# Which of the scan's three waits rides on the scan instruction

## The chip, the cores and the metric

One core of a Trainium2 chip runs the whole program. The metric is the device time of one execution in microseconds. The kernel before took 4498.1 us (median of three runs, 4490.55 to 4500.0).

## The reference

The input x is 16 images of 48 channels and 64 x 64 pixels, f32. Two layers follow one another, each a mixer and a small feed-forward net, both with a residual:

- layer 0: a channel norm, then a routed expert (depthwise 3x3 convolution, GELU, 1x1 convolution); then a net 48 -> 192 -> 48 whose operands are rounded to fp8 and whose sums to fp16.
- layer 1: a channel norm, a mask by the likeness to the centre pixel, a two-dimensional DCT, a layer norm, and four Mamba blocks, one for each 32 x 32 quadrant; the inverse DCT; then a net as in layer 0.

The Mamba block is where the change lies. For 96 inner channels d, 16 states s and 1024 positions t it computes

```
dA[t,d,s]  = exp(delta[t,d] * A[d,s])
dBu[t,d,s] = delta[t,d] * B[t,s] * xi[t,d]
h[t]       = dA[t] * h[t-1] + dBu[t]
y[t,d]     = sum over s of h[t,d,s] * C[t,s]
```

and then `out = (y + xi * D) * silu(z)` through a last projection.

## The kernel before

Of the kernel before, what the change touches and what calls it, by code (L numbers as in the profile page):

```python
# [72 lines left out]
def program(nc, a):  # L73
# [6 lines left out]
    def sem(name):  # L80
        return ctx.enter_context(nc.semaphore(name))

    with ctx:
# [120 lines left out]
        def two(b, rows=128):  # L204

            return ps[0:rows, b:b + 2, :].rearrange("p b n -> p (b n)")
# [70 lines left out]
        bu_ready = sem("bu_ready")  # L277
# [29 lines left out]
        def ps_before(s):  # L307
            return sum(SIZE[t] for t in range(s))
# [21 lines left out]
        def flat(t):  # L330
            return t.rearrange("p g r -> p (g r)")
# [10 lines left out]
        def stream_parts(first, last):  # L342

            if first:
                return ("ffn0",) * NCH + ("norm",) * NCH
            if last:
                return ("ffn1",) * NCH
            return ("ffn1",) * NCH + ("ffn0",) * NCH + ("norm",) * NCH
# [11 lines left out]
        def turned_out(c):  # L360
            return ps_before(T_OUT) + c + 1 + NG // 2 * (c >= NG // 2)
# [4 lines left out]
        def scan_stage(prep, first, step, conv, last, early=lambda slot, v: None):  # L366

            for slot in range(G):
                early(slot, 0)
                prep(slot, 0)  # L370
            first()
            for v in range(UNITS):
                for m in range(G):
                    if v + 1 < UNITS:
                        early(m, v + 1)
                    step(v, m)
                    conv(m, v)
                    if v + 1 < UNITS:
                        prep(m, v + 1)
            last()  # L380
# [769 lines left out]
        def _(dve):  # L1150
# [207 lines left out]
            def rest(p, last, linked):  # L1358

                base[0], steps[0] = p * CHAIN + 1 + PROLOGUE, linked  # L1360

                def prep(slot, v):

                    V = p * UNITS + v
                    if slot == DVE_DELTA:
                        dve.wait_ge(soft_act, V * 6 + 6)
                        dve.tensor_tensor(delta, delta, soft, ALU.add).then_inc(delta_ready, 1)  # L1367

                def step(v, m):

                    V = p * UNITS + v
                    n = V * G + m
                    if m == 0:
                        dve.wait_ge(b_ready, 2 * V + 2)
                    driven = two(2 + 2 * (m % 2))
                    dve.wait_ge(ubc_ready, n + 1)
                    dve.tensor_tensor(driven, driven, bmat[:, v % 2, :], ALU.mult).then_inc(bu_ready, 1)  # L1377
                    dve.wait_ge(da_ready, n + 1)
                    if v or m >= HSS:
                        dve.wait_ge(y_acc, V * GPB + (m - HSS) // TRIO + 1)  # L1380
                    dve.wait_ge(bu_ready, n + 1)
                    dve.tensor_tensor_scan(hs[:, m % HSS, :], da[:, m % DAS, :], driven, 0.0,  # L1382
                                           ALU.mult, ALU.add).then_inc(h_ready, 1)

                scan_stage(prep, lambda: None, step, lambda slot, v: None, lambda: None)

                for c in range(NG):
                    dve.wait_ge(pix_ps, p * PS_PAIR + turned_out(c))
                    part = flat(xd[:])[:, c * GB * R:(c + 1) * GB * R]  # L1390
                    dve.tensor_tensor(part, part, ps[:, BACK_BANK[c], 0:GB * R], ALU.add).then_inc(pix_dve, 1)

                if not last:
                    dve.wait_ge(x_back, (p + 1) * 16)
                for c in range(NG):
                    dve.wait_ge(pix_ps, p * PS_PAIR + ps_before(C_INVW) + c + 1)
                    part = x[:, c * 512:(c + 1) * 512]
                    dve.tensor_tensor(part, part, ps[0:R, c, :], ALU.add).then_inc(pix_dve, 1)
                stream(p * LN_PAIR + LN_FIRST, p * 2 * NCH + NCH, stream_parts(False, last), 2 * (p + 2), p + 1)
                assert last or steps[0] == CHAIN, steps  # L1400
# [223 lines left out]
```

## Time and profile before

| | |
|---|---|
| median of three runs | 4498.1 us (4490.55 to 4500.0) |
| profiled execution, span | 4505.8 us |
| PE busy | 4031.6 us, 89% |
| DVE busy | 3451.9 us, 77% |
| ACT / POOL busy | 2957.6 us / 2451.6 us |
| product L1377 | 768 x 1212 ns, 930.5 us |
| scan L1382 | 768 x 2287 ns, 1756.2 us |

The page gives no time of the profiled execution but its span; it is 7.7 us above the median of the runs. DVE is VectorE, PE TensorE, PEld its weight loads, ACT ScalarE, POOL GpSimd; "DVEq" is VectorE's sequencer. The busy shares are over stages with different limits: the eight scan stages take 354 to 365 us each, the stretches between them some 184 us.

### The profile page before, as it was taken

The page shows a single profiled execution, that of the slowest core. Times are in us where ns is not written, and L with a number is a line of the kernel's source. Part 1 is how long each engine was busy: PE and PEld are TensorE (multiplying, and loading weights), DVE is VectorE, ACT ScalarE, POOL GpSimd, SP SyncE. Part 2 cuts the span into 40 slices and gives each one's busy share as a digit, 9 for nine tenths or more (in the row PEclk, how much of TensorE's full clock was granted, in tenths as well). Part 3 has the DMA queues.
Part 4 walks back from the last instruction along what each step waited for, and adds up shares of the span by engine and source line. Part 5 has one row for each costly group of instructions (what it writes and reads, how often), then busy time and mean ns, then how long its engine had stood idle before and what let it go on. Part 6 is the DMA issues. An engine that isn't in the chain of part 4 may idle for free.

```text
span 4505.8 us, 48952 instructions
## 1 busy us (share of the span) xinstructions
PE 4031.6 (89%) x14264; PEld 1468.1 (33%) x14264; DVE 3451.9 (77%) x3053; ACT 2957.6 (66%) x3620; POOL 2451.6 (54%) x1116
## 2 busy tenths in 40 slices
PE   6889987999879998799987999889997999878997
PEld 2332234222342224322243223422234222342223
DVE  1469966799659996599965997769966799658996
ACT  2577747677577766677576775777747676575664
POOL 0147742577417773177722776247742577416773
PEclk9989999899989999899998999989989899887888
DMA  1157751677317762377524775257741677306661
GB/s 42 44 127 187 174 120 52 157 173 184 92 52 185 186 169 68 85 190 172 146 73 117 172 186 129 63 133 187 172 116 46 165 171 178 95 18 163 161 157 45
DMA packets 166935, 580.11 MB, mean 129 GB/s; under 512 B 22573, under 2 KB 23321, under 8 KB 163065
## 3 DMA queue, kind: packets, MB, share of 16 engines
q1 hardware_dynamic: 152280, 538.67, 49.3%
q10 hardware_dynamic: 14336, 37.76, 2.8%
q8 instruction: 132, 2.16, 0.2%
q14 instruction: 187, 1.52, 0.1%
HBM read 467.12 MB, written 71.48 MB: 120 GB/s over the span
## 4 chain that ended last, share of the span: by engine, by line
PE 56%; DVE 17%; issue 12%; ACT 10%; DMA 3%; POOL 1%; SPq 0%; DVEq 0%; ACTq 0%; POOLq 0%
PE ps L740 12%; PE ps L759 7%; PE ps L805 7%; DVE arena L1382 7%; DVE ps L1377 6%; PE ps L694 5%; PE ps L612 3%; PE ps L552 3%; PE ps L768 2%; PE ps L718 2%; PE ps L751 2%; ACT arena L903 2%; PE ps L726 2%; PE ps L702 2%; ACT arena L885 2%
## 5 line engine op out<-in xcount | busy, mean ns | idle before, releaser
L1464 POOL TENSOR_TENSOR arena<-arena 128x1024 f32<-128x1024 f32 x768 | 1855.3, 2422 | 749.4 <-DVE arena L1382 748.7
L1382 DVE TENSOR_TENSOR_SCAN arena<-arena,ps 128x1024 f32<-128x1024 f32 x768 | 1756.2, 2287 | 100.1 <-ACT arena L1073 4.3
L1073 ACT ACTIVATE arena<-arena,a_all 128x1024 f32<-128x1024 f32 x768 | 873.1, 1141 | 353.8 <-DVE arena L1382 240.2
L1377 DVE TENSOR_TENSOR ps<-ps,arena 128x1024 f32<-128x1024 f32 x768 | 930.5, 1212 | 149.3 <-PE ps L742 148.7
L740 PE MATMUL ps<-arena,spread 32*128 32x512 f32 x1536 | 896.0, 671 | 90.1 <-DVE arena L1382 61.7
L742 PE MATMUL ps<-arena,spread 32*128 32x512 f32 x1536 | 881.7, 672 | 0.0
L759 PE MATMUL ps<-arena,gather 128*32 128x512 f32 x3072 | 548.9, 660 | 6.7 <-POOL arena L1464 5.6
L805 PE MATMUL ps<-x 96*96 96x512 f32 x1008 | 505.6, 620 | 0.0
L740 PEld LDWEIGHTS ps<-arena,spread 32*128 32x128 f32 x1536 | 234.1, 191 | 726.2 <-issue 436.2
L694 PE MATMUL ps<-arena,w_in 96*96 96x512 f32 x512 | 294.3, 727 | 38.6 <-DMA arena<-xq 38.6
L1427 POOL TENSOR_TENSOR x<-x,arena 96x512 f32<-96x512 f32 x64 | 113.8, 1779 | 370.0 <-DVE arena L1246 370.0
L1038 ACT ACTIVATE arena<-ps 128x512 f32<-128x512 f32 x128 | 76.4, 597 | 307.1 <-PE ps L726 307.1
L805 PEld LDWEIGHTS ps<-x 96*96 96x96 f32 x1008 | 144.6, 164 | 337.4 <-issue 337.4
L552 PE MATMUL ps<-arena,average 96*96 96x512 f32 x400 | 220.5, 633 | 31.0 <-ACT arena L896 30.6
L860 ACT ACT_TABLE_LOAD x178 | 228.4, 1283 | 23.6 <-DMA wo<-in_wo 20.4
L1454 POOL TENSOR_TENSOR arena<-arena 96x1024 f32<-96x1024 f32 x64 | 150.9, 2357 | 169.3 <-DVE arena L1367 169.3
L759 PEld LDWEIGHTS ps<-arena,gather 128*32 128x32 f32 x3072 | 108.3, 116 | 398.1 <-issue 313.2
L885 ACT ACTIVATE arena<-ps,eps 96x512 f32<-96x512 f32 x200 | 136.4, 682 | 141.7 <-PE ps L552 141.7
L742 PEld LDWEIGHTS ps<-arena,spread 32*128 32x128 f32 x1536 | 228.8, 191 | 0.0
L1367 DVE TENSOR_TENSOR arena<-arena 96x1024 f32<-96x1024 f32 x64 | 76.7, 1199 | 191.5 <-ACT arena L1059 191.5
L1444 POOL MEMSET arena<- 96x6 f32 x8 | 0.8, 102 | 394.6 <-ACT xq L989 394.6
L1215 DVE TENSOR_TENSOR arena<-ps,arena 96x512 fp8e5<-96x512 f32 x128 | 86.8, 678 | 130.0 <-ACT arena L890 130.0
(154 smaller groups left out, 5635.4 us busy)
## 6 DMA issues: line engine op xcount, KB each, us to landing
arena<-dl SPq DMA_DIRECT2D x768, 512.0 KB, 5.4
dl<-arena ACTq DMA_DIRECT2D x64, 384.0 KB, 5.4
x<-pn SPq DMA_DIRECT2D x56, 247.5 KB, 5.2
arena<-in_x SPq DMA_DIRECT2D x9, 1536.0 KB, 14.9
arena<-xq SPq DMA_DIRECT2D x64, 192.0 KB, 6.8
arena<-arena ACTq DMA_DIRECT2D x64, 192.0 KB, 4.9
out<-x SPq DMA_DIRECT2D x64, 192.0 KB, 2.1
arena<-xq SPq DMA_DIRECT2D x64, 191.8 KB, 5.5
```

The costliest lines, as they stand in the source:

```text
L552: pe.matmul(ps[0:R, LN_DEPTH + j % LN_DEPTH, :], average[:], sq[:, j % LN_DEPTH, :], start=True, stop=True).then_inc(averaged, 1)
L694: mm = pe.matmul(ps[0:DI, 6 + c, :], w_in[:, q, j, :], xs[:, i, c * 512 + 2 * j:c * 512 + 2 * j + 512], start=(j == 0), stop=(j == 1))
L740: pe.matmul(ps[:, bank, :], spread[rows[0], r, :], u[rows[0], i, 0:512], start=True, stop=True)
L742: pe.matmul(ps[:, bank + 1, :], spread[rows[1], r, :], u_low[rows[1], i, :], start=True, stop=True).then_inc(ubc_ready, 1)
L759: mm = pe.matmul(ps[b * BLK:(b + 1) * BLK, c, :], gather[:, r, :], hs[:, (r * TRIO + b) % HSS, c * 512:(c + 1) * 512], start=False, stop=( ...
L805: mm = pe.matmul(ps[0:R, 7, :], diag[:, k, :], taps_of(win[:, v % 2], k), start=(k == 0), stop=(k == TAPS - 1), skip_group_check=True)
L860: exp_table = lambda: act.preload_act_table_set("natural_log_exp_and_others")
L885: act.activation(lnv[:, k, :], ps[0:R, LN_DEPTH + k, :], ACT.Ln, bias=eps[0:R, e:e + 1]).then_inc(logged, 1)
L1073: act.activation(da[:, m % DAS, :], dbc[:, m % DBC, :], ACT.Exp, scale=a_all[:, v // 2, m:m + 1]).then_inc(da_ready, 1)
L1377: dve.tensor_tensor(driven, driven, bmat[:, v % 2, :], ALU.mult).then_inc(bu_ready, 1)
L1382: dve.tensor_tensor_scan(hs[:, m % HSS, :], da[:, m % DAS, :], driven, 0.0, ALU.mult, ALU.add).then_inc(h_ready, 1)
L1464: pool.tensor_tensor(product, product, cmat[:, v % 2, :], ALU.mult).then_inc(pr_ready, 1)
```

## The change

The product's wait is stated in front of the other two. Nothing else is changed.

```
                     dve.tensor_tensor(driven, driven, bmat[:, v % 2, :], ALU.mult).then_inc(bu_ready, 1)
+                    dve.wait_ge(bu_ready, n + 1)
                     dve.wait_ge(da_ready, n + 1)
                     if v or m >= HSS:
                         dve.wait_ge(y_acc, V * GPB + (m - HSS) // TRIO + 1)
-                    dve.wait_ge(bu_ready, n + 1)
                     dve.tensor_tensor_scan(hs[:, m % HSS, :], da[:, m % DAS, :], driven, 0.0,
                                            ALU.mult, ALU.add).then_inc(h_ready, 1)
```

## Rows read from the trace of the kernel before

**Rows 1.** The page: span, busy time, chain that ended last by engine and by line.
```profile
span 4505.8 us, 48952 instructions
PE 4031.6 (89%) x14264; PEld 1468.1 (33%) x14264; DVE 3451.9 (77%) x3053; ACT 2957.6 (66%) x3620; POOL 2451.6 (54%) x1116
PE ps L740 12%; PE ps L759 7%; PE ps L805 7%; DVE arena L1382 7%; DVE ps L1377 6%; PE ps L694 5%; PE ps L612 3%; PE ps L552 3%; PE ps L768 2%; PE ps L718 2%; PE ps L751 2%; ACT arena L903 2%; PE ps L726 2%; PE ps L702 2%; ACT arena L885 2%
```

**Rows 2.** Windows: stretch, its us, busy time by engine, granted clock, DMA share, GB/s.
```profile
core 0: us, PE busy (x) PEld busy (x) DVE busy (x) ACT busy (x) POOL busy (x), PEclk, DMA share, GB/s
812.90:1173.10 360.20, 349.98 (x1133) 100.58 (x1132) 335.86 (x198) 245.03 (x265) 270.24 (x116) 0.96 0.69 168
1357.70:1712.10 354.40, 344.38 (x1132) 99.14 (x1130) 335.49 (x198) 245.07 (x265) 270.29 (x116) 0.97 0.71 170
...
4069.00:4432.30 363.30, 323.80 (x973) 84.54 (x972) 335.63 (x198) 215.71 (x234) 261.74 (x109) 0.83 0.63 154
...
1000.00:1076.00 76.00, 75.96 (x258) 22.36 (x254) 71.84 (x43) 55.56 (x64) 60.99 (x27) 1.00 0.71 170
```

**Rows 3.** Groups by line on DVE, whole span: busy us, mean ns, idle before.
```profile
L1382 DVE TENSOR_TENSOR_SCAN arena<-arena,ps 128x1024 f32<-128x1024 f32 x768 | 1756.2, 2287 | 100.1 <-ACT arena L1073 4.3 <-DVE ps L1377 0.5
L1226 DVE TENSOR_REDUCE chunk_sums<-arena 96x1 f32<-96x512 f32 x72 | 49.1, 682 | 2.5
```

**Rows 4.** Chain of waits, 1076 to 1082 us: start, us, what.
```profile
1076.49 1.24 DVE ps L1377
1077.73 0.03 issue
1077.76 0.05 DVEq L1381
1077.81 0.04 issue
1077.86 0.06 DVE arena L1382
```

**Rows 5.** DVE's sequencer instructions of L1381 and L1380: ns min/median/max.
```profile
L1381 DVEq EVENT_SEMAPHORE  x768: 21/50/50, 274.5 to 4429.9; - x192
L1380 DVEq ALU_OP  x90: 40/40/40, 307.5 to 3324.3; - x90
L1380 DVEq FUSED_REGOPS  x48: 46/46/46, 295.1 to 3286.8; - x48
```

**Rows 6.** Timeline of DVE, scan stage, first unit: start, us, instruction.
```profile
292.72 1.21 DVE L1377 TENSOR_TENSOR ps<-ps,arena 128x1024 f32<-128x1024 f32 x1
294.03 2.29 DVE L1382 TENSOR_TENSOR_SCAN arena<-arena,ps 128x1024 f32<-128x1024 f32 x1
```

**Rows 7.** Timeline of DVE around L1336, in the loop and in the first pair.
```profile
749.66 0.23 DVE L1333 TENSOR_TENSOR st<-st,nrm 128x64 f32<-128x64 f32 x1
750.01 0.23 DVE L1336 TENSOR_TENSOR nrm<-nrm 128x66 f32<-128x66 f32 x1
...
212.04 0.22 DVE L1333 TENSOR_TENSOR st<-st,nrm 128x64 f32<-128x64 f32 x1
212.30 0.23 DVE L1336 TENSOR_TENSOR nrm<-nrm 128x66 f32<-128x66 f32 x1
```

**Rows 8.** Who waited for whom, whole span: us, times, longest.
```profile
DVE ps L1377 <- PE ps L742: 148.7, 96, 8.6
...
PE ps L740 <- DVE arena L1382: 61.7, 60, 2.9
```

**Rows 9.** Chain of waits by line, 1000 to 1076.4 us.
```profile
by line: PE ps L740 28.8%; PE ps L805 19.8%; PE ps L759 17.0%; PE ps L702 4.9%; PE ps L751 4.9%; PE ps L710 4.9%; PE ps L768 4.9%; PE ps L694 4.7%; PE ps L726 4.5%; PE ps L718 4.5%; PE ps L811 1.3%; PE ps L742 0.4%; issue 0.1%
```

**Rows 10.** Chain of waits in the last unit of the second pair.
```profile
1129.02 1.24 DVE ps L1377
...
1151.75 1.24 DVE ps L1377
...
1155.29 1.22 DVE ps L1377
...
1170.73 0.04 issue
1170.78 2.30 DVE arena L1382
1173.07 0.07 issue
1173.14 2.37 POOL arena L1464
```

**Rows 11.** Last pair's scan stage, 4069 to 4432.3 us: chain by line; PE's and DVE's waits.
```profile
by line: DVE arena L1382 33.4%; DVE ps L1377 11.8%; PE ps L740 11.6%; PE ps L759 8.9%; PE ps L694 8.7%; ACT arena L1073 6.5%; PE ps L751 3.4%; issue 3.3%; PE ps L710 2.2%; PE ps L726 1.9%; PE ps L702 1.6%; PE ps L718 1.5%; ACT arena L1057 1
...
L740 PE MATMUL ps<-arena,spread 32*128 32x512 f32 x189 | 118.9, 717 | 26.3 <-DVE arena L1382 26.1
```

More of the change, by code:

```diff
@@ L1377, in step @@
                     dve.tensor_tensor(driven, driven, bmat[:, v % 2, :], ALU.mult).then_inc(bu_ready, 1)
+                    dve.wait_ge(bu_ready, n + 1)
                     dve.wait_ge(da_ready, n + 1)
@@ L1380, in step @@
                         dve.wait_ge(y_acc, V * GPB + (m - HSS) // TRIO + 1)
-                    dve.wait_ge(bu_ready, n + 1)
                     dve.tensor_tensor_scan(hs[:, m % HSS, :], da[:, m % DAS, :], driven, 0.0,
```

## Prediction

> **What bounds the kernel now.** I read the page first, then the windows of the scan stages, then DVE's groups by line, then the waits, and last the chain of waits in single stretches. On the page PE is 89% busy and DVE 77%, and the chain that ended last goes mostly through PE; the product L1377 has 6% of it [rows 1]. The windows show that in a scan stage both are near full: of 360.2 us PE is busy 350.0 and DVE 335.9 [rows 2]. Who leads changes inside the stage. From 1000 to 1076 us the chain is PE alone, with no line of DVE in it [rows 9], and PE is busy 75.96 of 76.00 us [rows 2], while DVE is behind PE by a small slack only. In the last unit, where TensorE has no next unit to prepare, DVE leads: the chain goes from product to product and leaves the stage through the last scan and GpSimd's product after it [rows 10]. The last pair has no convolution for TensorE (973 matmul rows against 1133 [rows 2]); there the scan has 33.4% and the product 11.8% of the chain, and PE waits 26.1 us for scans [rows 11]. Over the whole span PE waited 61.7 us for scans in 60 places, and DVE 148.7 us for PE in 96 [rows 8]: the two hand the lead to each other.
>
> **What the wait costs now.** Between product and scan DVE is idle, 100.1 us over 768 steps; less the 4.3 us that ScalarE ended, that is 95.8 / 768 = 125 ns a step [rows 3]. The chain of waits takes one such gap apart: 0.03 us after the product, 0.05 us of EVENT_SEMAPHORE at L1381, 0.04 us to the scan's start, 0.12 us in all [rows 4]. The semaphore instruction lasts 50 ns at most and 21 ns at least [rows 5]; the short one is that with a single wait, where the scan starts 1.31 us after the product's start [rows 6]. With the product's 1.21 us that leaves 0.10 us. Balancing 582 long gaps a, and 186 short ones of 0.10 us, against 95.8 us gives a = (95.8 - 18.6) / 582 = 0.133 us.
>
> **What it costs when it rides.** L1226 reads what the DVE instruction in front of it wrote and waits for it by a wait on itself: 2.5 us idle over 72, or 35 ns [rows 3]. That is the nearest row: a long instruction, the same engine, the same kind of wait. So a step of the 582 saves 0.133 - 0.035 = 0.098 us, and one of the 48 without `y_acc` saves 0.10 - 0.035 = 0.065 us. `da_ready` and `y_acc` then stand in the semaphore instruction, which the sequencer does while the product runs for 1.21 us; the cover is gone only if dA is late, and ScalarE ended the idle time before a scan for 4.3 us in all [rows 3]. Even doubled this is small.
>
> **The 138 steps with a register operation.** Here the change does not do what its words say. [...] The sequencer then waits for the product, does 40 or 46 ns of register work [rows 5], and passes the scan. The nearest row is L1336, whose own wait rides on a register operation in the loop: it starts 750.01 - 749.66 - 0.23 = 0.12 us after the end of L1333; in the first pair, where the value is a constant, 212.30 - 212.04 - 0.22 = 0.04 us [rows 7]. So these steps go from 0.10 to 0.12 us, 0.02 us worse. Bounds for them: -0.065 us if the wait were put on the scan after all, +0.04 us if another semaphore instruction stood behind.
>
> Sum over DVE's own time: 582 x 0.098 + 48 x 0.065 - 138 x 0.02 = 57.0 + 3.1 - 2.8 = 57.3 us, 75 ns a step on average. This is DVE's time, not the kernel's.
>
> [...]
>
> **What of it reaches the end.**
> - Last pair. All values are constants, 0.098 us a step. The product has 11.8% of 363.3 us on the chain, 42.9 us or 35 products of 1.22 us [rows 11]; each is followed by its gap: 35 x 0.098 = 3.4 us.
> - Last unit of the seven other pairs. Step 0 is on the chain (1129.02 us), and from 1151.75 to 1170.78 us DVE runs steps 6 to 11 one after another on it [rows 10]. That makes seven gaps, three of them (0, 6, 9) with a register operation and four without: 4 x 0.098 - 3 x 0.02 = 0.33 us, in six pairs 2.0 us; the seventh has constants, 7 x 0.098 = 0.7 us. Together 2.7 us.
> - The remaining places. The product's 6% of 4505.8 us are 270 us, or 221 products on the chain [rows 1]. Less 35 and 7 x 7 there are 137, at 75 ns 10.3 us. They lie before or between stretches in which PE leads without a gap [rows 9]. There PE's own work is close behind and takes the lead as soon as DVE is quicker, and DVE then waits for PE a little longer instead. I take 4 us of the 10.3.
>
> Sum 3.4 + 2.7 + 4 = 10.1 us: 4505.8 becomes 4495.7 in the profiled span. The median of the runs is 7.7 us below that span, so the forecast is 4498.1 - 10 = 4488 us. The floor is 6 us (remaining places nothing), the ceiling 3.4 + 2.7 + 10.3 = 16.4 us. What is late next is PE: L740 waits then for its own predecessors, and the product L1377 waits more for PE than its 148.7 us.
>
> **Rivals.**
> [...]
> 2. The granted clock makes more of it. [...] All of PE's excess at full clock: 363.3 us would come down towards DVE's 335.6 us plus some 10 us of gaps, about -17 us. A third of it on top gives 4482 us.
> 3. The same mechanism on the other side, slower than before. Stages with the same work take 354.4 us at clock 0.97 and 360.2 us at 0.96 [rows 2]: which one it is hangs on how PE's gaps fall. If the moved gaps turn the short stages into long ones, each costs 5.8 us. Two of them eat the gain; four give 4498 - 10 + 23 = 4511 us. This decides from the second stage on.
> 4. The register steps are not as I say. With the wait on the scan there also: 138 x 0.085 = 11.7 us more of DVE's time, of which at the same share (10 of 57) 2 us arrive: 4486 us.
>
> **Chances.** My case (6 to 16 us less) 0.55; rival 1 0.22; rival 2 0.10; rival 3 0.07; rival 4 0.06. The likeliest time is 4488 us. The range of 8 in 10 is 4477 to 4499 us: it holds the floor, the ceiling, rival 1, rival 4 and half of rival 2. A measurement of this kernel tells about 0.2%, 9 us. My case splits at it: some 0.35 of its 0.55 lies beyond 9 us, the rest within, and with rivals 2 and 4 (0.16, nearly all beyond) faster has 0.51, the same 0.42 (0.20 of my case, rival 1), slower 0.07 (rival 3).
>
> **What would show it.** The idle time before L1382 falls from 100.1 to about 43 us (582 and 48 steps at 35 ns, 138 at 0.12 us, ScalarE's 4.3 us); gaps in steps 0, 6 and 9 of units 1 to 7 are 0.12 us in the first six pairs and 0.035 us in the last two. EVENT_SEMAPHORE is still there 768 times, but off the chain. The idle time of L1377 for PE rises from 148.7 us by the 47 us that don't arrive, to near 195. The last pair's stage shrinks by 3 us or more, the others by about 1. I am wrong if the gap does not fall to 35 ns, if the stages in which PE leads shrink as much as the last one, or if granted clocks of a stage differ by more than 0.02 and the time with them.

## Result, and the profile after

The changed kernel takes 4470.7 us (median of five runs, 4464.05 to 4477.27) against 4498.1 us; the ratio is 0.9942, 95% interval 0.9927 to 0.9957. Measured again on another occasion (ten runs beside fifteen) it was 0.9957, 0.9939 to 0.9975. So the change takes 26 us off by the first ratio and 19 by the second (their intervals reach from 11 to 33 us), two to two and a half times the 10 us forecast, and the first result lies below the range.

The page after shows it in two places: span and busy time, and the chain by line.

```profile
span 4462.2 us, 48952 instructions
PE 3996.7 (90%) x14264; PEld 1459.7 (33%) x14264; DVE 3457.6 (77%) x3053; ACT 2956.1 (66%) x3620; POOL 2451.5 (55%) x1116
...
PE ps L740 11%; PE ps L759 8%; PE ps L805 8%; DVE ps L1377 5%; PE ps L694 4%; DVE arena L1382 4%; PE ps L612 3%; PE ps L552 3%; POOL arena L1464 3%; PE ps L718 3%; PE ps L768 3%; PE ps L726 2%; ACT arena L903 2%; PE ps L751 2%; PE ps L710 2%
```

Against [rows 1] DVE is busy for 6 us more and PE for 34.9 us less, on exactly the same 14264 matmul rows. PE did no less work; it did it at a higher granted clock (mean 0.939 against 0.930). Part of this is which executions were profiled: that of before is the slowest of its five (4505.8 us), that of the changed kernel the fastest (4464.05 us). Over all runs of the two kernels the mean clocks are 0.9341 and 0.9363, 0.0022 apart and not 0.009. The higher clock is still a first sign that more arrived than DVE's saved time.

The groups by line on DVE, whole span (busy us, mean ns, idle before), answer to [rows 3], and the sequencer instructions of the line that now states the last wait to [rows 5]:

```profile
L1382 DVE TENSOR_TENSOR_SCAN arena<-arena,ps 128x1024 f32<-128x1024 f32 x768 | 1756.1, 2287 | 41.1 <-ACT arena L1073 2.0
L1377 DVE TENSOR_TENSOR ps<-ps,arena 128x1024 f32<-128x1024 f32 x768 | 931.9, 1213 | 168.7 <-PE ps L742 167.4
```

```profile
L1381 DVEq EVENT_SEMAPHORE  x582: 49/50/121, 301.5 to 4385.3; - x194
L1381 DVEq ALU_OP  x90: 40/40/40, 311.3 to 3304.7; - x90
L1381 DVEq FUSED_REGOPS  x48: 46/46/46, 298.9 to 3270.7; - x48
```

All 768 semaphore instructions are still there, 582 at L1381 with two waits (50 ns, median) and 186 at L1379 with one (21 ns). The idle time before the scan fell from 100.1 to 41.1 us; forecast was 43. The timeline of DVE shows three steps in a row, the first with the wait on the scan, the second with it on a register operation:

```profile
1150.67 1.21 DVE L1377 TENSOR_TENSOR ps<-ps,arena 128x1024 f32<-128x1024 f32 x1
1151.91 2.29 DVE L1382 TENSOR_TENSOR_SCAN arena<-arena,ps 128x1024 f32<-128x1024 f32 x1
1154.12 1.21 DVE L1377 TENSOR_TENSOR ps<-ps,arena 128x1024 f32<-128x1024 f32 x1
1155.44 2.29 DVE L1382 TENSOR_TENSOR_SCAN arena<-arena,ps 128x1024 f32<-128x1024 f32 x1
1157.65 1.21 DVE L1377 TENSOR_TENSOR ps<-ps,arena 128x1024 f32<-128x1024 f32 x1
1158.89 2.29 DVE L1382 TENSOR_TENSOR_SCAN arena<-arena,ps 128x1024 f32<-128x1024 f32 x1
```

The chain of waits takes the second and the third of these steps apart (start, us, what):

```profile
1154.12 1.22 DVE ps L1377
1155.33 0.03 issue
1155.36 0.04 DVEq L1381
1155.40 0.04 issue
1155.44 0.06 DVE arena L1382
1155.51 0.94 issue
1156.45 0.05 DVEq L1381
1156.50 1.15 issue
1157.65 1.22 DVE ps L1377
1158.87 0.02 issue
1158.89 0.05 DVE arena L1382
```

In the second step the register operation of L1381 (0.04 us) comes 0.03 us behind the product's end, and the scan 0.04 us behind it. In the third the semaphore instruction (0.05 us) is over 1.15 us before the product starts, and the scan starts 0.02 us after the product's end.

Product's start to scan's start is 1.24 us where the wait rides and 1.32 us where a register operation holds it, against 1.34 and 1.31 us before. So 59 us of idle time went, 56.7 us of it not ended by ScalarE, as forecast (57.3). What was wrong is how much of it arrives, and what it sets off.

Windows cut by unit tell where. A unit is cut at the start of its first scan, the last one ends with its last scan. "Loop pairs" are here the first seven pairs, which have the same work (the convolution included); the last pair is told apart. The columns are as in [rows 2]. Of the kernel before: units 1 to 6 of the first pair, the same of the seventh pair, the last unit of the first pair, and of the last pair units 1 to 6 and the last unit:

```profile
319.88:587.02 267.14, 265.32 (x886) 77.80 (x888) 253.14 (x150) 196.42 (x216) 210.70 (x91) 1.00 0.72 177
3566.58:3837.74 271.16, 268.48 (x886) 78.70 (x888) 253.28 (x151) 196.76 (x216) 210.58 (x91) 0.99 0.72 174
587.02:629.67 42.65, 36.84 (x116) 9.12 (x112) 39.91 (x23) 15.68 (x15) 29.34 (x13) 0.84 0.43 103
4116.75:4389.59 272.84, 250.25 (x768) 66.03 (x768) 253.27 (x150) 174.81 (x192) 202.20 (x85) 0.86 0.64 157
4389.59:4432.30 42.71, 32.36 (x92) 7.62 (x92) 39.97 (x23) 11.14 (x10) 29.32 (x13) 0.64 0.40 99
```

The same five stretches of the changed kernel:

```profile
322.13:588.32 266.19, 264.91 (x886) 77.85 (x888) 253.89 (x151) 196.30 (x216) 210.62 (x91) 1.00 0.73 177
3542.52:3808.62 266.10, 264.91 (x888) 77.93 (x888) 254.02 (x151) 196.38 (x217) 210.80 (x91) 1.00 0.72 177
588.32:628.83 40.51, 35.21 (x116) 8.74 (x112) 39.91 (x23) 15.64 (x15) 29.30 (x13) 0.87 0.45 109
...
4080.66:4350.48 269.82, 248.94 (x770) 65.77 (x768) 253.56 (x151) 174.13 (x193) 202.24 (x85) 0.87 0.64 159
4350.48:4390.67 40.19, 26.38 (x94) 6.09 (x92) 39.81 (x23) 11.32 (x11) 29.44 (x13) 0.79 0.42 105
```

Three things are to be seen. Units 1 to 6, where the granted clock is 1.00, go from 267.14 to 266.19 us. In the seventh pair of before they take 271.16 us at a clock of 0.99: 6.8 us at half of the full clock lie in it, and no pair of the changed kernel has such a stretch there. The last unit falls by 2.1 us in a pair of the loop and by 2.5 us in the last pair, more than its twelve steps of DVE (at most 12 x 0.098 = 1.2 us) can give, and its clock is higher.

The whole stage of the seventh pair, of the one kernel and then of the other:

```profile
3519.54:3884.60 365.06, 354.92 (x1133) 101.99 (x1132) 336.01 (x198) 245.23 (x265) 270.16 (x116) 0.94 0.69 166
```

```profile
3497.58:3850.77 353.19, 346.20 (x1133) 100.17 (x1132) 336.35 (x198) 244.73 (x265) 270.25 (x116) 0.97 0.70 171
```

It shrinks by 11.9 us, the last pair's by 6.1 (363.29 to 357.23 us). Two of the signs of being wrong that the prediction names have come: a stage in which PE leads shrinks as much as the last one, and a stage's granted clock moves by more than 0.02 and its time with it. The row of 0.94 was there before the change; the prediction's "0.96 and 0.97 in the others" passed over it.

### The profile page after: what moved, and what is told of

It is laid out like the page before. It is cut to its first block, busy times and chain, and to the rows that moved or that the text cites. A ratio compares the mean times of both kernels' runs of the same rounds, so it can differ in the third digit from the quotient of the medians.

```text
span 4462.2 us, 48952 instructions
## 1 busy us (share of the span) xinstructions
PE 3996.7 (90%) x14264; PEld 1459.7 (33%) x14264; DVE 3457.6 (77%) x3053; ACT 2956.1 (66%) x3620; POOL 2451.5 (55%) x1116
## 4 chain that ended last, share of the span: by engine, by line
PE 56%; DVE 13%; issue 13%; ACT 10%; POOL 4%; DMA 3%; SPq 0%; DVEq 0%; ACTq 0%; POOLq 0%
PE ps L740 11%; PE ps L759 8%; PE ps L805 8%; DVE ps L1377 5%; PE ps L694 4%; DVE arena L1382 4%; PE ps L612 3%; PE ps L552 3%; POOL arena L1464 3%; PE ps L718 3%; PE ps L768 3%; PE ps L726 2%; ACT arena L903 2%; PE ps L751 2%; PE ps L710 2%
## 5 line engine op out<-in xcount | busy, mean ns | idle before, releaser
L1382 DVE TENSOR_TENSOR_SCAN arena<-arena,ps 128x1024 f32<-128x1024 f32 x768 | 1756.1, 2287 | 41.1 <-ACT arena L1073 2.0
L740 PE MATMUL ps<-arena,spread 32*128 32x512 f32 x1536 | 888.6, 666 | 82.8 <-DVE arena L1382 56.7
L742 PE MATMUL ps<-arena,spread 32*128 32x512 f32 x1536 | 874.8, 667 | 0.0
L759 PE MATMUL ps<-arena,gather 128*32 128x512 f32 x3072 | 537.7, 648 | 7.4 <-POOL arena L1464 5.3
L742 PEld LDWEIGHTS ps<-arena,spread 32*128 32x128 f32 x1536 | 227.7, 189 | 0.0
```

Of the source, the lines that this page charges most:

```text
L740: pe.matmul(ps[:, bank, :], spread[rows[0], r, :], u[rows[0], i, 0:512], start=True, stop=True)
L742: pe.matmul(ps[:, bank + 1, :], spread[rows[1], r, :], u_low[rows[1], i, :], start=True, stop=True).then_inc(ubc_ready, 1)
L759: mm = pe.matmul(ps[b * BLK:(b + 1) * BLK, c, :], gather[:, r, :], hs[:, (r * TRIO + b) % HSS, c * 512:(c + 1) * 512], start=False, stop=( ...
```

## Experiments

Two theories were tested; "low-clock stretch" means a stretch in which TensorE's granted clock is half of full speed, as from 597.5 to 607.6 us in the last unit of the first pair of before, where the window shows 0.50 (from 3600 to 3640 us it shows 1.00). A: what arrives is DVE's own saved time on the chain, at an unchanged clock, 9 to 12 us. B: DVE's saving shortens the waits of TensorE for scans, and with them the low-clock stretches, so that the time falls by more than DVE saves. Ratios are to the kernel before on the same chip, with 95% intervals; that kernel's median was 4493.3 us beside the first four, 4496.5 beside the next four, 4503.2 beside the three after, 4493.6 beside the last.

### The change in the last unit alone, and everywhere else

```
+                    rides = v == UNITS - 1        # or: v < UNITS - 1
+                    if rides:
+                        dve.wait_ge(bu_ready, n + 1)
                     dve.wait_ge(da_ready, n + 1)
...
-                    dve.wait_ge(bu_ready, n + 1)
+                    if not rides:
+                        dve.wait_ge(bu_ready, n + 1)
```

> The product's wait is stated first in the last unit (12 of 96 steps) of each pair only; the other seven units are as before. Theory A (what arrives is DVE's own saved time, only where the chain runs through DVE, and TensorE's rate is unchanged): seven chain gaps in each of seven pairs plus a share of the last pair, 3 us less than before. [...]

Measured: 4488.85 us, ratio 0.9986 (0.9974 to 0.9999), some 6 us (0.4 to 12). A's 3 us are within it. B would bring here the 2.1 us by which this unit differs between the two kernels (42.65 and 40.51 us), in seven pairs 15 us, and that is not within it. The last unit takes 42.16 us in the first pair, not 40.5.

> The complement: the product's wait is stated first in units 0 to 6, the last unit as before. Theory A: 6 us less than before, two thirds of a whole of 9 to 10. Theory B: the rest of the 27 us after the last unit's share, 9 to 14 us less, and with it fewer low-clock stretches at the stages' start. If both parts together fall well short of 27 us, the parts need one another.

Measured: 4470.14 us, ratio 0.9943 (0.9923 to 0.9962), some 25 us. So B in its first form, with the gain in the last unit alone, is wrong, and A's 6 us too. The wait in the other seven units is enough for nearly the whole effect. The windows of the last unit of the first pair, first of the one kernel, then of the other:

```profile
588.00:630.16 42.16, 36.87 (x116) 9.04 (x112) 39.92 (x23) 15.65 (x15) 29.29 (x13) 0.84 0.43 105
```

```profile
586.15:629.62 43.47, 37.84 (x116) 9.36 (x112) 40.02 (x23) 15.67 (x15) 29.34 (x13) 0.80 0.41 101
```

Neither part alone gets this unit to 40.51 us; together they do. The low clock inside it differs (0.84, 0.80 and 0.87); that this hangs on when TensorE comes to the unit is argued, not tested. The second window is from a run of 4487.15 us, 17 us above that kernel's median, so the profile can't say where its 25 us lie.

### All 768 steps

```
+                    in_loop = not isinstance(p, int)
+                    if in_loop and (v or m >= HSS):
+                        dve.wait_ge(y_acc, V * GPB + (m - HSS) // TRIO + 1)
                     dve.wait_ge(ubc_ready, n + 1)
+                    if not in_loop and (v or m >= HSS):
+                        dve.wait_ge(y_acc, V * GPB + (m - HSS) // TRIO + 1)
                     dve.tensor_tensor(driven, driven, bmat[:, v % 2, :], ALU.mult).then_inc(bu_ready, 1)
+                    dve.wait_ge(bu_ready, n + 1)
                     dve.wait_ge(da_ready, n + 1)
-                    if v or m >= HSS:
-                        dve.wait_ge(y_acc, V * GPB + (m - HSS) // TRIO + 1)
-                    dve.wait_ge(bu_ready, n + 1)
```

> The wait for y_acc is moved in front of the product, so that no register operation stands between product and scan; the product's wait then rides on the scan in all 768 steps. DVE's gap goes from 0.122-0.130 to 0.035 us in the 138 steps, 12.5 us more of DVE's own time than the changed kernel, 70 us in all. Theory A: 1.5 us less than the changed kernel, 11 us less than before. Theory B: 138 / 768 of the steps, more of them in the last unit (3 of 12) than elsewhere: 3 to 8 us less than the changed kernel, 30 to 35 us less than before.

Measured: 4478.67 us, ratio 0.9960 (0.9945 to 0.9976). DVE's idle time before the scan fell to 27.9 us, as meant, and the kernel is still not faster than the changed one (0.9942 and 0.9957, intervals overlapping). In its profile six of the seven last units in the loop take 42.0 to 43.0 us, with 13.7 us or more at half clock, where in the changed kernel five of seven take 40.51 us with 10.2 us. The mean clock of its runs is 0.9337, lower than the 0.9366 of the changed kernel. Less time on DVE did not show as less time for the kernel; both theories missed this. The edit also puts the wait for `y_acc` ahead of the product, but the trace gives all of the product's 186.0 us of idle time to PE's L742 and none to the sums over the states, so that wait did not cost anything there.

### The other direction

```
                     dve.wait_ge(bu_ready, n + 1)
+                    settled(dve)
```

> The other direction: an empty sequencer operation behind the wait for the product makes two semaphore instructions of it ahead of the scan, which then holds no wait. The gap between product and scan grows from 0.13 us to some 0.17 to 0.20 us, 35 to 50 us more of DVE's own time. Theory A: both engines lead in turn, and what makes DVE slower arrives at about 0.4 of its size: 15 to 20 us more than before. Theory B: the same and the low-clock stretches grow with PE's waits, 25 us or more.

Measured: 4529.1 us, ratio 1.0075 (1.0056 to 1.0093), some 34 us. DVE's idle time before the scan went from 100.1 to 142.4 us, 42 us more. Here 0.8 of DVE's added time arrives, against A's 0.4; B's "25 us or more" came. But the mean clock of its runs is 0.9338, only 0.001 below that of the kernel before beside it (0.9348), so the clock is the smaller part of the 34 us. In its profile all seven loop pairs have low-clock stretches in units 1 to 6, 3.4 to 10.2 us each, which then take 270.6 to 273.8 us.

### TensorE kept busy in the last pair

```
                     if last:
+                        if slot in CONV_TAPS:
+                            if slot == min(CONV_TAPS) and v + 1 < UNITS:
+                                pe.wait_ge(sz_ready, 2 * (p * UNITS + v + 2))
+                            for k in CONV_TAPS[slot]:
+                                pe.matmul(ps[0:R, 7, :], diag[:, k, :], taps_of(win[:, v % 2], k),
+                                          start=(k == 0), stop=(k == TAPS - 1), skip_group_check=True)
                         return
```

> The kernel before, and in the last pair, which has no next pair to convolve for, TensorE does the 9 taps of every unit all the same, into a bank that nobody reads, on what lies in x. It is work on top that the result does not need. Theory B (a wait of TensorE for the scan lowers its granted clock, and that is what DVE's saving is multiplied by): the last stage's granted clock goes from 0.83 to some 0.97 and the stage from 363 us to 354 to 357, though PE does 144 more matmul rows; the kernel is 6 to 9 us faster than before. Theory A (clock beside the point): PE has 60 us more to do in a stage where it leads half the time, the stage gets longer, 5 us or more slower.

> The same taps in the last pair of the changed kernel. Theory B: the last stage takes 353 to 355 us as the others do, 2 to 4 us less than the changed kernel, and the step from before to after in this stage shrinks from 6.1 us to 1 to 2 us, so that both kernels with taps differ by 4 us less than both without. Theory A: the stage keeps its difference of 3 us or more between before and after, whatever the clock.

Measured: 4498.36 us, ratio 1.0006 (0.9994 to 1.0019), and 4473.04 us, ratio 0.9945 (0.9927 to 0.9963). The last stage, first without, then with the change:

```profile
4056.39:4420.29 363.90, 343.75 (x1117) 100.51 (x1116) 336.23 (x198) 215.11 (x234) 262.00 (x109) 0.95 0.64 154
```

```profile
4036.91:4392.77 355.86, 339.34 (x1117) 99.19 (x1116) 336.29 (x198) 214.69 (x234) 261.90 (x109) 0.96 0.66 157
```

The clock rose from 0.83 to 0.95 as B said, but the stage stayed at 363.9 us; PE is busy there for 20 us more (343.75 against 323.80), so the added matmuls took what the clock gave. The step between the two kernels did not shrink in this stage (8.0 us against 6.1) nor in the whole (25 us): here B is wrong. Of A the step of 3 us or more in this stage came; its 5 us or more that the taps should cost did not.

### TensorE kept busy in the last unit

```
+                    if v == UNITS - 1 and m in (0, 1, 2, 3):
+                        if m == 0:
+                            pe.wait_ge(mo_copied, 2 * (p * QUADS + QUADS - 1))
+                        pe.matmul(ps[0:R, 6, :], diag[:, 0, :], x[:, 0:512], start=True, stop=True,
+                                  skip_group_check=True)
```

> The kernel before with four more f32 matmuls (0.86 us each) in steps 0 to 3 of the last unit of every pair, into bank 6 that nobody reads then, where TensorE waited 1.64 and 1.41 us for scans and its clock fell for 3.4 and then 10.2 us. Theory B: the low-clock stretch of the unit is gone or halved, at 0.45 us a us: 3 to 6 us a pair less, less 1 us for matmuls that do not fit into the waits, in all 10 to 25 us faster than before. Theory A: no stretch in which TensorE leads gets shorter; the extra matmuls cost 0 to 1 us a pair, 0 to 7 us slower.

> The same four matmuls in the changed kernel. Theory B: since the clock no longer depends on the waits in this unit, the step from before to after with these matmuls in both is smaller than without them: 10 to 18 us instead of 23 to 27. Theory A: the step is the same 23 to 27 us.

Measured: 4499.45 us, ratio 1.0011 (0.9996 to 1.0026), and 4468.18 us, ratio 0.9929 (0.9909 to 0.9948). The last unit of the first pair, first without, then with the change:

```profile
588.75:629.95 41.20, 36.06 (x124) 9.33 (x120) 39.81 (x23) 15.67 (x15) 29.41 (x13) 0.96 0.43 107
```

```profile
585.62:625.99 40.37, 34.52 (x124) 8.98 (x120) 39.81 (x23) 15.65 (x15) 29.38 (x13) 1.00 0.44 109
```

With the clock near full the unit's step is 41.20 - 40.37 = 0.8 us, which is what DVE's own nine gaps of 0.098 us less three of 0.02 us come to. (The 0.96 is one stretch of 3.4 us at half clock. Two of the filled changed kernel's last units have such a stretch too and take 40.37 us all the same.) Of the 2.1 us of the plain kernels 0.8 us are then DVE's and 1.3 us go with the clock, as an estimate, since the four matmuls themselves move other work. In the whole B is wrong: the filled kernel of before is not faster (A's side), and the step did not get smaller but is 31 us by the medians, more than A's as well. The profile of the filled kernel of before tells why: in four of its seven loop pairs a low-clock stretch lies in units 1 to 6. In this profile the low clock that the fill took from the last unit came in other units.

### Where the clock drops in units 1 to 6

The tally over the profiles was then: with the wait off the scan in these units (the kernel before, the last-unit kernel, the two filled ones) a low-clock stretch in 8 of 28 loop pairs; with the wait on the scan (five kernels) in 0 of 35; in the slower kernel in 7 of 7. Five of the eight stand at the head of unit 2, three at that of unit 6; seven of the eight last 6.8 us. The kernel before has one of them in its own profile, and one in the profile with taps in the last pair, whose loop pairs are the same; four are in the filled kernel of before. The timeline of PE at the head of unit 2 (start, us, instruction, idle before and who ended it), in the fifth pair of the last-unit kernel, where units 0 to 6 are as before, and in the first pair of the changed kernel:

```profile
2520.01 1.11 PE L740 MATMUL ps<-arena,spread 32*128 32x512 f32 x1 [0.90 <-DVE arena L1386]
...
2520.92 1.05 PE L740 MATMUL ps<-arena,spread 32*128 32x512 f32 x1
```

```profile
363.83 0.69 PE L740 MATMUL ps<-arena,spread 32*128 32x512 f32 x1 [0.22 <-DVE arena L1382]
...
364.37 0.59 PE L740 MATMUL ps<-arena,spread 32*128 32x512 f32 x1
```

Right behind the wait of 0.90 us the same matmul takes 1.11 and 1.05 us, where after a wait of 0.22 us it takes 0.69 and 0.59 us, and the granted clock of the first kernel is 0.50 from 2520.5 to 2522 us. In the other seven the stretch begins 0.2 to 1.4 us after that matmul. The wait, for a scan at the end of unit 1, is 0.7 to 0.9 us long in 21 of the 28 pairs in which DVE's saving is missing in that unit (in four of seven of the kernel before, without a low-clock stretch behind any of these four), 0.22 us or less in the changed kernel, and 1.34 to 1.46 us in the slower kernel. The length of one wait does not decide it. In the sixth pair of the kernel before TensorE waits 1.61 us there for a DMA transfer, and no low-clock stretch follows:

```profile
3061.49 0.69 PE L740 MATMUL ps<-arena,spread 32*128 32x512 f32 x1 [1.61 <-DMA arena<-arena]
```

In seven pairs of the kernels in which the wait rides TensorE waits 0.79 to 1.38 us for such a transfer at the head of unit 2 or 6, again with no low-clock stretch behind. What can be tested is DVE's pace in unit 1. Two kernels did, one that rides in units 0 and 1 alone (`rides = v < 2`), and one that has the empty operation in unit 1 alone (`if v == 1: settled(dve)`).

> The product's wait is stated first in units 0 and 1 only. Some 88 us into a stage, at the head of unit 2, TensorE waits for a scan: 0.90 us in the kernel before, 0.22 us in the changed one. Theory B' (what is new against theory B: the costly drop of the clock stands there, in some of the pairs of before and in none of the changed kernel): the wait is 0.3 us or less in all seven loop pairs and none has a low-clock stretch in units 1 to 6, whose segment takes 266.5 to 267 us in all of them; 7 to 10 us faster than before with the two units' own gain. Theory A: DVE's own gain in 24 of 96 steps, 4 to 5 us, and the drops as often as before (in a quarter of the pairs).

Measured: 4492.21 us, ratio 0.9991 (0.9973 to 1.0009). That tells it neither from no change nor from A's 4 to 5 us or B's 7 to 10 (the medians differ by 11 us, the means by 5). TensorE's wait for the scan at the head of unit 2 is 0.22 us or below in all seven loop pairs and there is no drop of the clock there; six pairs take 266.45 to 266.53 us. The seventh has a drop at the head of unit 6, before which the wait is off the scan, and takes 270.52 us; there TensorE had waited 0.92 us for a transfer. B' (the theory with the drop put in this place) holds in its place; its time is not settled.

> The empty sequencer operation of the slower kernel, in unit 1 only: 12 steps a pair, some 50 ns each, 0.6 us more of DVE's own time a pair, 5 us in all. Theory B': TensorE's wait at the head of unit 2 grows from 0.90 to 1.3 us or more and the clock drops there in six or seven of the seven loop pairs instead of a quarter of them, 3.2 us each: 15 to 24 us slower than before. Theory A: at most 5 us slower.

Measured: 4513.93 us, ratio 1.0027 (1.0010 to 1.0043), some 12 us (4 to 19), between A's 5 and B's 15. In six of seven loop pairs the clock drops at the head of unit 2, behind waits of 0.96 to 1.46 us for the scan. In the one without, TensorE waited 1.49 us for a transfer and then only 0.27 us for the scan. One of the six with a drop, units 1 to 6 of the second pair:

```profile
870.64:1140.47 269.83, 266.68 (x886) 78.38 (x888) 253.44 (x150) 196.50 (x216) 210.78 (x91) 0.99 0.73 175
```

That is 2.7 us more than 267.14 us. The one loop pair without a drop takes 268.34 us, 1.2 us more; so a stretch of 3.4 us goes with another 1.5 us, which more than doubles what the slower unit costs by itself.

> The product's wait rides in all 768 steps (y_acc ahead of the product), and the four idle matmuls keep TensorE busy in the last unit. This is the version that the runs point to. Theory B': the last unit takes 40.2 us without a low-clock stretch, against 42 to 43 us in the kernel where all ride and 40.5 us in the changed one; 4460 to 4466 us, 4 to 10 us less than the changed kernel. Theory A: the extra matmuls cost what they do not find room for, 4475 to 4482 us.

Measured: 4461.91 us, ratio 0.9914 (0.9886 to 0.9942), 9 us below the changed kernel's medians, as B' expected. The last unit takes 40.19 us in six of the seven loop pairs; in the seventh it takes 50.52 us, with 27 us at half clock. This kernel is the fastest of all, 0.9 per cent below the kernel before, but its interval reaches to that of the changed kernel; it is likely better, not shown to be.

> The changed kernel once more, beside the kernel before on one chip. What the other runs say of it: units 1 to 6 take 266.2 us in all seven loop pairs with no low-clock stretch in any (theory B': so far in none of 42 pairs of kernels in which the wait rides in these units, in 8 of 28 where it does not), units 1 to 6 of the last pair 269.8 us, the last unit 40.5 us in most pairs, and 18 to 28 us less than the kernel before. Theory A: 9 to 12 us less, and the first result of 27 us was in part the luck of five runs.

Measured: 4471.21 us, ratio 0.9957 (0.9939 to 0.9975), some 19 us (11 to 27): B's 18 to 28 us came, and A's 9 to 12 only just reach into the interval. Units 1 to 6 take 266.18 to 266.55 us in all seven pairs, none with a low-clock stretch (0 of 49 with the runs since), 269.83 us in the last pair; the last unit takes 40.51 us in five of seven.

## Why the prediction was wrong

**Right.** The gap of 35 ns where the wait rides, the 0.13 us where a register operation holds it (0.12 forecast), DVE's sum (56.7 against 57.3 us), the direction. The wait for the product cost 0.133 us in a semaphore instruction in front of the scan and 0.035 us on the scan. That in the 138 steps the register operation would hold this wait was the author's estimate, which no row of before shows; the trace after shows it, with the register operation 0.03 us behind the product's end.

**The failed step** is "I take 4 us of the 10.3", with its reason, "there PE's own work is close behind and takes the lead as soon as DVE is quicker", and with it the smallness of the two terms before it. Two things were wrong.

- Its size at an unchanged clock. Units 1 to 6 shrank by 0.95 us in each loop pair at a granted clock of 1.00 in both kernels, 6.6 us over seven, where 4 us were forecast for all remaining places together. The last unit was put at 2.7 us in the seven pairs and its own share is 0.8 us a pair, 5.6 us: what arrives there fits all twelve steps, not seven. The last pair was put at 3.4 us and gave 6.1, 3.0 of them in units 1 to 6 (its clock went from 0.83 to 0.85 as well, so this term is not free of the clock). That makes 18.3 us against 10.1.
- The clock. I gave it 0.10 as rival 2 and put it in the last pair. It acts in the loop pairs too, in two places: at the head of unit 2 or 6, where a low-clock stretch of 6.8 us goes with some 3.2 us (270.32 against 267.17 us in the last-unit kernel) or 4.0 us (271.16 against 267.14), and in the last unit, with 1.3 us a pair.

How much of the whole is the clock's is worked out, not shown. Two counts give 10 and 7 us.

- By the profiles. The kernel before has 14 loop pairs on record (its own and those of its copy with taps in the last pair), the changed kernel 21 (its two profiles and that of its copy with taps). From the one to the other the mean of units 1 to 6 falls from 267.8 to 266.3 us, 10.6 us over seven, that of the last unit from 43.3 to 41.4 us, 13.5 us, and unit 0 gets 2 us longer in all. With the last pair's 6.1 us this is 28 us, above the 19 and 26 of the ratios, since the changed kernel's profiles are of runs 3 to 7 us below their medians and the first of before is of one 8 us above. 10 us of it are beyond the 18.3, and most of them lie in the last unit, not at the heads of units 2 and 6.
- By the runs. Every run has its time and its mean granted clock. A fit over the 209 runs of all kernels, one offset a kernel and one common slope, gives 3.3 us less for 0.001 more clock, with 3 us of scatter. At a clock of 0.935 the kernel before stands at 4494 us and the changed one at 4477 us: 17 us without the clock. The mean clocks are 0.9341 and 0.9363, worth 7 us more.

So 17 to 18 us come at an unchanged clock. That is a little above the ceiling of 16.4 us but still inside the range (21 us less); with the clock's part on top the time leaves it. The mis-sized shares are the larger error. The fit also orders the experiments without idle matmuls. At equal clock 42 us more in DVE's gaps cost 30 us, 9 us less (the last-unit kernel) give 6, 51 us less (all but the last unit) 16, 59 us less (the changed kernel) 17, and 72 us less (all steps) 23. Its slope holds within a kernel and is no price for clock as such: taps in the last pair raise the mean clock by 0.010 at the same time.

Shown by experiment is that DVE's pace in unit 1 sets whether the clock drops at the head of unit 2 (slower: six of seven pairs; quicker: none of seven, as in all other kernels in which it is quicker there; unchanged: five of 28). That it does so through the wait of TensorE for a scan fits these rows and is argued; waits of 1.0 to 1.6 us for a transfer, just ahead of the same place, had no such stretch behind them in any of seven pairs.

**The wait for PE.** The idle time of the product for PE was to go to 195 us and went to 167: less was lost there than forecast, which is the same error seen from DVE's side.

**Open.** Unit 0 varies between 43 and 50 us with the low-clock stretches at its head, in both kernels. Its mean in the loop pairs is 46.2 and 46.3 us in two profiles of before and 46.4, 47.8 and 45.4 us in three of the changed kernel: no difference is shown. Why the kernel in which all waits ride has the lower mean clock (0.9337) was not settled; at equal clock it would be 6 us quicker than the changed one.

## What to carry to other kernels

Try stating first the wait that ends last: on the scan it cost 35 ns here, in a semaphore instruction in front of it 100 to 133. Check in the trace where it lands: in the 138 steps with an operation on a register between the stated waits the scan still came 0.12 to 0.13 us behind the product, against 0.10 us before. Where two engines share the lead, don't discount the saving by "the other is close behind" without a row that shows by how much. Look for stages of the same work that differ in time and granted clock before the change, as the 365 us at 0.94 did here: a change on VectorE in unit 1 moved the low-clock stretches of TensorE at the head of unit 2, for better (none of seven pairs) or worse (six of seven). And compare several executions, since one profile here can be off its kernel's median by 8 to 17 us.

## What the runs showed that I had not expected

- A wait of TensorE for a scan of 0.7 to 0.9 us at the head of unit 2, amid otherwise full work, is followed by the low clock in some pairs and not in others of the same kernel; of 0.96 to 1.46 us in 13 of 13 pairs; of 0.22 us or less in none where the wait rides. Waits of 1.0 to 1.6 us for a transfer, just ahead of the same place, had none behind them.
- Within a scan stage of the loop pairs a microsecond at half clock goes with 0.45 us (fit over the loop stages of the first ten profiles).
- 42 us added to DVE's gaps cost 34 us, 59 us taken away gave 19 to 26, and 72 us taken away gave 18 (11 to 25). The response is not even; that it turns back is not shown, since the intervals overlap and at equal clock it does not.
